# Weight columns of a pre-norm graph attention kernel computed beside the chain of running sums

**Profiler page.** The page is one execution under the profiler, slowest core; times in us unless marked ns, Lnnn a source line. Parts: engine busy times, 40 slices in busy tenths (PEclk is TensorE's granted clock), DMA queues, the critical chain, the costliest instruction groups (busy, mean ns, idle before and its releaser), DMA issues.

```text
span 1989.5 us, 26865 instructions
## 1 busy us (share of the span) xinstructions
PE 1484.7 (75%) x8592; PEld 1040.2 (52%) x8592; DVE 1578.0 (79%) x3291; ACT 1157.5 (58%) x1733; POOL 702.4 (35%) x819
## 2 busy tenths in 40 slices
PE   3878777787778777778787778777778777778852
PEld 2555545555555555555555555455555555555532
DVE  4588877788787888877888787888887788888765
ACT  2565665575665575665575665575665565665543
POOL 2243323443233443224443223443223433223331
PEclk9888888898888898889898889898888888889875
DMA  5277777787777787777787777787777787777676
GB/s 201 86 255 298 277 264 268 259 320 294 270 273 272 270 327 287 277 263 283 270 321 295 266 270 271 275 330 299 264 272 277 266 320 293 273 266 289 237 276 254
DMA packets 150111, 543.43 MB, mean 273 GB/s; under 512 B 18098, under 2 KB 18098, under 8 KB 133588
## 3 DMA queue, kind: packets, MB, share of 16 engines
q1 hardware_dynamic: 90756, 338.27, 44.7%
q0 software_dynamic: 57344, 202.93, 28.6%
q10 hardware_dynamic: 1872, 0.53, 0.1%
HBM read 271.59 MB, written 270.08 MB: 272 GB/s over the span
## 4 chain that ended last, share of the span: by engine, by line
issue 24%; POOL 21%; PE 20%; DMA 17%; DVE 14%; ACT 3%; SPq 1%; POOLq 0%; ACTq 0%; DVEq 0%
PE psY L858 12%; POOL gat L357 11%; POOL ysort L346 9%; DMA tb<-ysort 8%; DMA ysort<-yst,rank 7%; PE psT L899 6%; DVE x_sb L649 3%; DVE tb L678 2%; DVE junk_d L587 2%; DVE qmax L574 2%; DVE h_sb L565 2%; ACT psT L465 1%; DVE tb L666 1%; DMA tab<-tb 1%; PE psT L887 1%
## 5 line engine op out<-in xcount | busy, mean ns | idle before, releaser
L858 PE MATMUL psY<-w_sb,h_sb 128*128 128x257 f16 x6144 | 759.7, 284 | 66.1 <-ACT yst L459 53.8
L858 PEld LDWEIGHTS psY<-w_sb,h_sb 128*128 128x128 f16 x6144 | 619.3, 102 | 236.7 <-ACT yst L459 81.9
L357 POOL DMA_INDIRECT gat<-tab,ri x256 | 328.6, 1284 | 927.7 <-PE psT L899 747.6
L876 PE MATMUL psC<-yst,mask 128*128 128x512 f32 x1024 | 509.9, 644 | 31.2 <-DVE mask L600 31.1
L459 ACT ACTIVATE yst<-psY 128x514 f32<-128x514 f32 x256 | 152.0, 594 | 524.2 <-PE psY L858 255.7
L899 PE MATMUL psT<-ident,gat 128*128 128x128 f32 x1024 | 194.6, 353 | 209.4 <-DVE x_sb L649 178.2
L876 PEld LDWEIGHTS psC<-yst,mask 128*128 128x128 f32 x1024 | 202.7, 209 | 258.9 <-issue 241.3
L587 DVE SCALAR_TENSOR_TENSOR junk_d<-qrow,yst,tie 128x1024 int8<-128x1024 f32 x256 | 322.0, 1284 | 0.0
L465 ACT ACTIVATE psT<-psT,bias,out_scale 128x512 f32<-128x512 f32 x256 | 186.7, 739 | 221.8 <-PE psT L899 221.1
L440 ACT ACTIVATE junk_a<-qrow,kcol,qk_scale 128x1024 int8<-128x1024 f32 x256 | 314.7, 1230 | 0.0
L346 POOL DMA_INDIRECT ysort<-yst,rank x256 | 269.6, 1053 | 100.3 <-issue 75.6
(11 more groups left out here) (80 smaller groups left out, 812.1 us busy)
## 6 DMA issues: line engine op xcount, KB each, us to landing
tab<-tb SPq DMA_DIRECT2D x128, 1032.0 KB, 4.5
tb<-ysort SPq DMA_DIRECT2D x128, 516.0 KB, 5.6
x_sb<-in_x_dram SPq DMA_DIRECT2D x128, 512.0 KB, 5.6
out_dram<-x_sb SPq DMA_DIRECT2D x128, 512.0 KB, 3.0
ysort<-yst,rank POOLq DMA_INDIRECT x256, 5.8
gat<-tab,ri POOLq DMA_INDIRECT x256, 6.5
gat<-in_adj_dram SPq DMA_DIRECT2D x4, 256.0 KB, 8.4
tab<-row SPq DMA_DIRECT2D x32, 2.0 KB
```

Source lines behind the costliest of these rows:

```text
L357: nc.gpsimd.indirect_dma_start(gat[:, t, :], None, tab[b % 2], bass.IndirectOffsetOnAxis(ap=ri[:, b % 2, t:t + 1], axis=0))\
L858: step = nc.tensor.matmul(psY[:, t % 2, j, 0:WB], h_sb[:, hp, c, t * P:(t + 1) * P], w_sb[:, wp, c, j * WB:(j + 1) * WB], start=(c == 0 an ...
L876: step = nc.tensor.matmul(psC[:, i, :], mask[:, t % MB, i, :], yst[:, t, 1:O + 1], start=(t == 0), stop=(t == NT - 1))
```

**Old kernel.**

| | value |
|---|---|
| median of 3 runs | 1987.96 us (1985.1 to 1997.12) |
| the profiled execution | 1991.45 us, span 1989.5 us |
| busy: PE, DVE, ACT, POOL | 75%, 79%, 58%, 35% of the span |
| chain of waits, largest shares | issue 24%, POOL 21%, PE 20%, DMA 17%, DVE 14% |
| DVE idle ahead of `dcol` (L609), waiting for PE | 217.3 us in 32 waits |
| PE's clock granted | 0.868 of full speed |

**Computes.**

```python
h = jnp.maximum(_layernorm(x, axis=-1), 0.0)          # x: 32 x 512 x 1024
q = jnp.einsum('c,bcn->bn', wq, h)
k = jnp.einsum('c,bcn->bn', wk, h)
scores = q[:, None, :] + k[:, :, None]
scores = jnp.where(scores > 0, scores, 0.01 * scores)
att = jax.nn.softmax(scores, axis=-1)
agg = jnp.einsum('bcn,bmn->bcm', h, att)
out = jnp.einsum('oc,bcm->bom', adj, agg) + bm[None, :, None]
return x + jax.nn.relu(out)
```

**Modification.** The second exponential is written to `u2` for the masks and with a minus sign to `yst`. Sums over the eight weights of a partition are made on Pool by three shifted additions, PE makes the starts from the totals with two matrices, ACT copies them out, and Pool adds them and writes the weight columns of the table. The chain of sums now covers 512 columns instead of 513 and waits for each reload by itself. The order of steps on every engine is new.

```diff
+            def weight_prefix(b):
+                n = 4 * b
+                for i in range(4):
+                    pool.wait_ge(s_rel[i], 16 * (b + 1))
...
+                w = tb[:, :, RW + U2C:RW + U2C + 2].rearrange("p j c -> p c j")
+                nc.gpsimd.tensor_copy(wsum[0][:, :, PAD:], w).then_inc(s_ws, 1)
...
+                nc.gpsimd.tensor_tensor(wsums[:, :, :], wsum[2][:, :, PAD:], wsum[2][:, :, 0:NT], ALU.add)\
+                  .then_inc(s_ws, 1)
+            def weight_columns(b):
+                pool.wait_ge(s_ws, 4 * b + 4)
+                pool.wait_ge(s_Dr, b + 1)
+                nc.gpsimd.tensor_tensor(tb[:, :, 0], wsums[:, 1, :], dcol[:, 0:1].broadcast_to([P, NT]), ALU.add)
+                nc.gpsimd.tensor_tensor(tb[:, :, RW], wsums[:, 0, :], dcol[:, 1:2].broadcast_to([P, NT]), ALU.add)\
+                  .then_inc(s_df, 1)
...
+            def weight_seeds_out(b):                       # ACT
+                act.wait_ge(s_D, b + 1)
...
+                nc.scalar.activation(dcol[:, :], psT[:, 0, 0:2], ACT.Copy)
+                nc.scalar.activation(row0[:, 0:1], psT[0:1, 0, 1:2], ACT.Copy).then_inc(s_Dr, 1)
...
-            def small_steps(b):                            # DVE: reduce_sum, nu2 and row0, all gone
...
             def sum_before(b, j):
-                s1, ys = tb[:, j, 0:O + 1], tb[:, j, RW:RW + O + 1]
+                s1, ys = tb[:, j, 1:O + 1], tb[:, j, RW + 1:RW + O + 1]
...
+                if j % 2 == 0:
+                    dve.wait_ge(s_rel[j // 2], 16 * (b + 1))
                 if j == 0:
                     dve.wait_ge(s_C, NT * (b + 1))
                     dve.wait_ge(s_r0, b + 1)
-                    dve.wait_ge(s_Dr, b + 1)
-                    dve.wait_ge(s_nu, b + 1)
...
             def weight_seeds(b):                           # PE
-                pe.wait_ge(s_rel[0], 32 * (b + 1))
-                pe.wait_ge(s_rel[1], 32 * (b + 1))
+                pe.wait_ge(s_ws, 4 * b + 4)
...
             def write_table(b, i):
                 sp.wait_ge(s_ch, after_done(b, 2 * i + 1))
+                sp.wait_ge(s_df, b + 1)
```

More of the change, by code:

```diff
@@ L82, in preln_graph_attention_kernel @@
         before = sb("before", [P, P], f32)
-        after = sb("after", [P, P], f32)
+        not_before = sb("not_before", [P, P], f32)
+        minus_ones = sb("minus_ones", [P, P], f32)
         ones = sb("ones", [P, P], f32)
@@ L109, in preln_graph_attention_kernel @@
         dcol = sb("dcol", [P, 2], f32)
-        nu2 = sb("nu2", [P, NT], f32)
+        u2 = sb("u2", [P, NT], f32)
+        PAD = 4
+        wsum = [sb(f"wsum{i}", [P, 2, PAD + NT], f32) for i in range(3)]
+        wsums = sb("wsums", [P, 2, NT], f32)
         d1 = sb("d1", [P, NT], f32)
@@ L172, in preln_graph_attention_kernel @@
         s_scat = [sem(f"rows_sorted{t}") for t in range(NT)]
-        s_rel = [sem(f"sorted_loaded{h}") for h in range(2)]
+        s_rel = [sem(f"sorted_loaded{i}") for i in range(4)]
         s_mask = sem("masks_ready")
@@ L198, in is_batch @@
             return 0 <= b < NB
-        PERIODS = range(-3, NB + 2)
+        PERIODS = range(-2, NB + 3)
         def before_done(b, j):
@@ L265, in _ @@
             for k in PERIODS:
[L266 to L272, removed]
-                    for i in range(0, 4):
[L274 to L290, removed]
+                if is_batch(k - 3):
+                    store(k - 3, 0)
+                if is_batch(k + 1) and k + 1 >= XS:
+                    load_x(k + 1, 0)
+                if is_batch(k - 3):
+                    store(k - 3, 1)
+                if is_batch(k + 1) and k + 1 >= XS:
+                    load_x(k + 1, 1)
+                if is_batch(k - 3):
+                    store(k - 3, 2)
+                if is_batch(k + 1) and k + 1 >= XS:
+                    load_x(k + 1, 2)
+                if is_batch(k - 3):
+                    store(k - 3, 3)
+                if is_batch(k + 1) and k + 1 >= XS:
+                    load_x(k + 1, 3)
+                if is_batch(k - 1):
+                    for i in range(0, 4):
+                        load_sorted(k - 1, i)
+                    for i in range(0, 3):
+                        write_table(k - 1, i)
+                    write_row0(k - 1)
+                    write_table(k - 1, 3)
             for o in range(OT):
@@ L297, in _ @@
             nc.gpsimd.memset(ones[:, :], 1.0).then_inc(s_fill, 1)
+            nc.gpsimd.memset(minus_ones[:, :], -1.0).then_inc(s_fill, 1)
+            for w in wsum:
+                nc.gpsimd.memset(w[:, :, :], 0.0)
             nc.gpsimd.memset(tie[:, :], TIE).then_inc(s_fill, 1)
@@ L311, in _ @@
                                     pattern=[[1, P]], channel_multiplier=-1)
-            nc.gpsimd.affine_select(out=after[:, :], in_=ones[:, :], compare_op=ALU.is_ge, fill=0.0, base=0,
+            nc.gpsimd.affine_select(out=not_before[:, :], in_=minus_ones[:, :], compare_op=ALU.is_ge, fill=0.0, base=0,
                                     pattern=[[-1, P]], channel_multiplier=1)
@@ L343, in scatter @@
                 if t == 0 and b >= 1:
-                    pool.wait_ge(s_rel[0], 32 * b)
-                    pool.wait_ge(s_rel[1], 32 * b)
+                    for i in range(4):
+                        pool.wait_ge(s_rel[i], 16 * b)
                 nc.gpsimd.indirect_dma_start(ysort, bass.IndirectOffsetOnAxis(ap=rank[:, t:t + 1], axis=0),
@@ L361, in _ @@
             for k in PERIODS:
-                if is_batch(k - 1):
-                    for i in range(4, 8):
-                        scatter(k - 1, i)
+                if is_batch(k):
+                    weight_prefix(k)
+                    weight_columns(k)
+                if is_batch(k + 2):
+                    inverse_root(k + 2)
+                if is_batch(k):
+                    for i in range(0, 6):
+                        gather(k, i)
                 if is_batch(k + 1):
[L366 to L369, removed]
+                    scatter(k + 1, 0)
                 if is_batch(k):
-                    scatter(k, 0)
-                if is_batch(k - 1):
-                    gather(k - 1, 4)
+                    gather(k, 6)
+                if is_batch(k + 1):
+                    for i in range(1, 3):
+                        scatter(k + 1, i)
                 if is_batch(k):
[L375 to L381, removed]
+                    gather(k, 7)
+                if is_batch(k + 1):
+                    for i in range(3, 8):
+                        scatter(k + 1, i)
         @block.scalar
@@ L470, in _ @@
             for k in PERIODS:
+                if is_batch(k - 1):
+                    q_row(k - 1, 1)
+                if is_batch(k - 3):
+                    relu(k - 3, 5)
+                if is_batch(k):
+                    h_hi(k, 0)
+                    normalize(k, 1)
+                if is_batch(k - 3):
+                    for t in range(6, 8):
+                        relu(k - 3, t)
+                if is_batch(k - 1):
+                    weights(k - 1)
+                if is_batch(k):
+                    normalize(k, 2)
+                    for t in range(1, 4):
+                        h_hi(k, t)
@@ new lines, in _ @@
+                if is_batch(k - 2):
+                    r_exp(k - 2)
+                if is_batch(k):
+                    normalize(k, 3)
+                if is_batch(k - 1):
+                    for t in range(0, 3):
+                        sign(k - 1, t)
+                if is_batch(k):
+                    for t in range(0, 2):
+                        y_row(k, t)
+                if is_batch(k - 2):
+                    for t in range(0, 4):
+                        second_scaled(k - 2, t)
@@ new lines, in _ @@
+                if is_batch(k):
+                    y_row(k, 2)
+                if is_batch(k - 1):
+                    sign(k - 1, 3)
+                if is_batch(k):
+                    y_row(k, 3)
+                if is_batch(k - 1):
+                    sign(k - 1, 4)
+                if is_batch(k - 2):
+                    for t in range(4, 7):
+                        second_scaled(k - 2, t)
+                if is_batch(k - 1):
+                    sign(k - 1, 5)
+                    first_row(k - 1)
+                    sign(k - 1, 6)
@@ new lines, in _ @@
+                if is_batch(k - 2):
+                    second_scaled(k - 2, 7)
+                if is_batch(k):
+                    y_row(k, 4)
+                if is_batch(k - 1):
+                    sign(k - 1, 7)
+                if is_batch(k):
+                    y_row(k, 5)
+                if is_batch(k - 1):
+                    weight_seeds_out(k - 1)
+                if is_batch(k):
+                    y_row(k, 6)
+                if is_batch(k - 2):
+                    for t in range(0, 2):
+                        relu(k - 2, t)
@@ L471, in _ @@
+                if is_batch(k):
+                    y_row(k, 7)
+                if is_batch(k - 2):
```

(137 more changed lines are left out.)

101 lines of the change are left out of this document (55 added, 46 removed).

**Estimate beforehand.** A loop of reloads, chain of sums, table writes, gathers and scatters binds the 58.96 us period; minus 4.5, minus 1.8, plus 1.5, plus 1.3 give minus 3.5 us, about 112 us off 1988 over 32 batches: 1876 us, range 1825 to 1945.

**Outcome.** The kernel now needs 4.7% less time.

The changed kernel takes 1897.74 us (median of 4 runs, 1884.89 to 1907.76) against 1991.5 us before (4 runs): ratio 0.9527, 95% interval 0.9444 to 0.9609. It is faster, by about 94 us. The profiled execution took 1888.16 us, with a span of 1886.3 us; two of the four runs took about 1886 us and two about 1907.

What follows compares the result with a forecast made beforehand.

Steps and rivals of the forecast that it cites:

- The sign: Whole kernel: faster by over 1% given 0.87, within 1% 0.07, slower by over 1% 0.06.
- Start of the chain: First running sum waits for the first reload (about 1044), not the fourth plus seeds and reduction (1048.80): minus 4.5 us a period.
- q_and_k out of the chain: On DVE, the reordering takes q_and_k out of the last stretch of the running sums: minus 1.8 us a period.
- waits inside it: Y tiles before PE's weight seeds, and transposes behind them feeding additions, lengthen the chain of sums by 1.5 us.
- Later gathers: Table_rows stands behind more steps, so chain's end to first gather grows from 6 to about 8 us: net plus 1.3 us.
- The other side: Late weight seeds delay additions, weight columns and table writes; gathers start 6 us later than the shorter chain allows: about 2030 us.

**Why the forecast of the time came out, and which of its steps failed.**

The change made the kernel 4.7% faster, 1991.5 to 1897.74 us. The main cause is that the chain of running sums starts after the first reload, instead of after all four, the weights' seed products and DVE's small steps, together with an order of steps that puts ten sums, instead of three, ahead of the first addition of the batch before. The number for the start: with the new kernel's first sum held back until all four reloads are in, the time is 1962.97 us, so 65 of the 94 us are gone. The number for the order: the new functions (weight sums on Pool, PE and ACT, first sum after the first reload) in the old order take 2045.34 us, and the old functions in the new order 2032.02 us. Each half alone is slower than before.

The forecast was 1876 us, from a loop of 58.96 us (reload, chain, table, gathers, scatters) shortened by 3.5 us a batch. The sign was right, and the reloads, gathers and scatters of that loop do lie on the chain of waits; between reloads and gathers it runs in both kernels through PE's seed products, the transposes, y tiles and ACT's steps, and not through the first sums. The mean period fell by 3.64 us. That this is so near to 3.5 is luck: the terms were off by up to 2 us each and cancel. The forecast multiplied by 32 batches (112 us); 25 steady periods gave 91 us and the two ends 12 us between the profiled executions, and the medians differ by 94 us.

- **Start of the chain, forecast -4.5 us.** The term was mis-sized: the first sum came 6.4 us earlier after the first reload's issue (10.29 to 3.93). The forecast had put the landing at "about 1044", where the shortest landing it had itself read, 3.9 us, gives 1043.0, and it went by one period in which the first sum came after 9.7 us, where the mean is 10.29.
- **q_and_k out of the chain and waits inside it, forecast -1.8 and +1.5 us, so the chain about as long as before.** It grew by 1.6 us, 16.54 to 18.16. The step that failed is the cause: the forecast said that three y tiles ahead of the weight seeds would hold them back, and that Pool's new work "overlaps the chain". PE had done its y tiles and stood idle 2.0 us a batch ahead of the seed products, waiting for the fourth reload and Pool's four steps. The transposes of the batch before share the seeds' PSUM bank and come behind them in PE's order, then a ReLU, then the addition in the middle of the chain, where DVE idled 2.67 us a batch. With a constant column in place of Pool's totals, so that the products wait for neither, that idle time fell to 0.59 us, the chain to 16.38 us and the kernel to 1839.77 us. Pool's work overlapped DVE's sums, but it lay on the path to the additions between them. The growth of the chain sits in the 15 of 25 batches in which the transposes or the y tile behind PE's wait took longer than they do at the full clock (19.03 us; 16.86 in the others), after PE had idled 2.41 us, and 1.27 in the others.
- **Later gathers, forecast +1.3 us.** The gap from the chain's end to the first gather grew by 0.3 us, not 2, and the stretch of gathers and scatters shrank by 0.8 us: together -0.5 us. `table_rows` did move back, from 1.3 to 5.5 us behind the chain's end, as the forecast said. But before, the first gather had not waited for it: it waited for the last transposes of the batch before and came 4.75 us after `table_rows`. The move used up that slack, and the gather now comes 0.93 us after it.
- **The scatters' landing, not in the forecast.** From the last scatter's issue to the first reload's issue it takes 6.26 us instead of 4.72. The stage follows the order and not the functions: the old functions in the new order show 6.01 us, the new functions in the old order 4.66. With a small fourth load of x it stayed at 6.37 us; with two of four pieces of x small, loads and stores, it fell to 3.46 us. So the scatters' landing depends on the loads and stores of x, of which the new order leaves a store under way while the last scatter travels; but that run took away more traffic than the order had moved, and a gather is under way at that time too, so how much of the 1.5 us each of them accounts for stays open. The Trainium skill, DMA: Bandwidth & Descriptors, section "Queues, rings and completion order", says that a DMA engine takes turns between the queues that have work for it; the runs agree as far as scatters landed after 5.4 us with less traffic of the other queue and after 7.6 with all of it; the taking of turns itself is not seen in them.
- **The other side, forecast as late seeds that make gathers start 6 us later, about 2030 us.** Something near it happened in the old order with the new functions: DVE waited 6.39 us ahead of the first addition, the chain took 23.71 us and the kernel 2045 us. The seed products were not late there (9.96 us after the first reload's issue, 11.7 in the changed kernel); the addition that hangs on them stood behind three sums only. The new order put ten sums ahead of it and left 2.67 us of the wait.

**What to carry to other kernels.**

When a chain gets a part of its inputs earlier, look for the other work that stands between its links and for what that work waits on, through the fixed order of another engine too; the early start is worth only as much as can run before the first such link. Moving small steps to an idle engine takes them off one path and can put them on another: ask who waits for their result. Judge a reordering by the landing times of transfers that it brings together, and not by the engines' busy time alone. A step moved back costs only what exceeds the slack behind it, so read what the step after it really waits for. Where PE stands idle, look at the granted clock and the durations of its products right behind the wait.

**What the hardware showed that I had not expected.**

Pool's small operations came in two durations, which go with DVE's work beside them. Pool's timeline in the changed kernel, with DVE in its sums (and one other operation with two operands in SBUF) until 1056.41, then idle, then in an addition from PSUM until 1058.9, then in sums again:

```profile
1053.25 0.58 POOL L359 TENSOR_TENSOR wsum<-wsum 128x16 f32<-128x16 f32 x1
...
1054.58 0.59 POOL L368 TENSOR_TENSOR wsums<-wsum 128x16 f32<-128x16 f32 x1
...
1056.60 0.20 POOL L329 TENSOR_TENSOR var_eps<-mean_var,eps 128x4 f32<-128x4 f32 x1
...
1058.55 0.20 POOL L337 TENSOR_TENSOR rs<-rs,minus_half 128x4 f32<-128x4 f32 x1
...
1059.10 0.60 POOL L341 TENSOR_TENSOR rstd<-rs 128x4 f32<-128x4 f32 x1
```

Over the whole trace the median of a 128x16 addition on Pool is 0.58 us beside DVE's sums (74 of them) and 0.21 us beside an idle DVE (15); for 128x4, leaving out the power operation (1.04 us), it is 0.58 (70) beside the sums, 0.20 (115) beside additions that read PSUM and 0.20 (66) beside an idle DVE. In the run with the new functions in the old order, where DVE is idle during the prefix, all 96 additions have a median of 0.21 us. So of the 2.0 us that PE waited, an estimated 1.1 us (three additions at 0.58 instead of 0.21) are this slowdown; no run took it away by itself. The Trainium skill, SBUF — State Buffer, section "Who interferes with whom", says that a DVE instruction with two SBUF inputs contends with a GpSimd instruction that reads SBUF, and one with at most one SBUF input, outside the modes that use two ports, does not. The trace agrees: all but the first two of a batch's 16 sums read two operands in SBUF, the additions one in PSUM and one in SBUF.

The other surprise was PE's clock. These are PE's rows behind the seed products in two periods of the changed kernel, and the stretches from seed products to the end of the y tile:

```profile
997.90 0.59 PE L929 MATMUL psT<-wsums,before 128*128 128x1 f32 x2 [2.62 <-POOL wsums L368]
...
999.26 1.94 PE L941 MATMUL psT<-ident,gat 128*128 128x128 f32 x8 [0.35 <-issue]
1001.00 4.54 PE L901 MATMUL psY<-w_sb,h_sb 128*128 128x257 f16 x24
```

```profile
1055.22 0.38 PE L929 MATMUL psT<-wsums,before 128*128 128x1 f32 x2 [1.05 <-POOL wsums L368]
...
1056.17 1.06 PE L941 MATMUL psT<-ident,gat 128*128 128x128 f32 x8 [0.35 <-issue]
1057.08 2.85 PE L901 MATMUL psY<-w_sb,h_sb 128*128 128x257 f16 x24
```

```profile
core 0: us, PE busy (x) PEld busy (x) DVE busy (x) ACT busy (x) POOL busy (x), PEclk, DMA share, GB/s
997.90:1005.54 7.64, 7.29 (x38) 6.04 (x39) 3.37 (x5) 2.19 (x5) 3.50 (x11) 0.57 0.67 277
1055.22:1059.93 4.71, 4.36 (x38) 3.98 (x39) 3.50 (x6) 2.11 (x5) 3.17 (x10) 1.00 0.54 224
```

The same work took 7.64 us at a granted clock of 0.57 of full speed, which is for the most part the lower of the two levels (1.2 GHz), and 4.71 us at the full 2.4 GHz. PE had idled 2.62 us ahead of the first and 1.05 us ahead of the second. In the kernel before, PE idled 5.3 us a batch ahead of its seed products, and the eight transposes took 1.94 us in all 25 batches; with the constant column in place of Pool's totals it did not idle there, and they took 1.06 us in 24 of 25. So a wait of PE may cost more than its own length: the kernel's period was 56.90 us in the batches with slowed products and 55.03 us in the others. The waits differ too between these batches, so the clock's share of the 1.9 us is open.
